# Moving the final scaling of two layer norms from VectorE to ScalarE in a four-sequence decoder kernel

### What does this kernel compute?

```python
def _layernorm(x, axis=-1, eps=1e-05):
    m = jnp.mean(x, axis=axis, keepdims=True)
    v = jnp.var(x, axis=axis, keepdims=True)
    return (x - m) / jnp.sqrt(v + eps)
...
        qp = jax.nn.elu(q) + 1.0
        kp = jax.nn.elu(k) + 1.0
        kv = jnp.einsum('bhsd,bhse->bhde', kp, v)
        z = jnp.einsum('bhsd,bhd->bhs', qp, kp.sum(axis=2))[..., None]
        attn = jnp.einsum('bhsd,bhde->bhse', qp, kv) / (z + EPS)
...
        def step(state, inp):
            d, b, c, u = inp
            dA = jnp.exp(d[..., None] * A)
            state = state * dA + (d * u)[..., None] * b[:, None, :]
            y = jnp.einsum('bdn,bn->bd', state, c)
            return (state, y)
        state0 = jnp.zeros((Bsz, d_inner, d_state), x.dtype)
        _, ys = jax.lax.scan(step, state0, (dt_t, B_t, C_t, u_t))
        y = jnp.moveaxis(ys, 0, 2)
        y = y + D[None, :, None] * x
        y = y * silu(z)
...
    x = _layernorm(x + _L0_attn_ref(x, ...), axis=-1)
    x = _layernorm(x + _L0_xattn_ref(ctx_1024, x, ...), axis=-1)
    x = _layernorm(x + _L0_ffn_ref(x, ...), axis=-1)
    x = _layernorm(x + _L1_attn_ref(x, ...), axis=-1)
    x = _layernorm(x + _L1_xattn_ref(x, ctx_1024, ...), axis=-1)
    x = _layernorm(x + _L1_ffn_ref(x, ...), axis=-1)
```

### What was edited?

`ln_last` on VectorE, (x - mean) * rstd, gives way to `ln_last_act` on ScalarE, an activation Identity with scale rstd and bias -mean * rstd, for both norms of the first stage, except the second norm of the last sequence. GpSimd computes the bias in one more 128x1 instruction per tile behind the power. ScalarE's last steps stand in units 28 to 31 (first norm) and 3 and 5 of the next sequence (second norm), where VectorE's stood in 27 to 30 and 2 and 4.

```diff
--- before.py
+++ after.py
@@ -111,7 +111,7 @@
         rsum = sb("rsum", [P, 2, D])
         st6 = sb("st6", [P, 2, 8])
         mv = sb("mv", [P, 2, 2])
-        rstd = sb("rstd", [P, 2, 2])
+        rstd = sb("rstd", [P, 2, 4])
         mhalf = sb("mhalf", [P, 16])
         shared_end = sb.at
 
@@ -124,6 +124,7 @@
         ln_moments = sem("ln_moments")
         ln_eps = sem("ln_eps")
         ln_rstd = sem("ln_rstd")
+        ln_shift = sem("ln_shift")
         ln_out = sem("ln_out")
         stored = sem("stored")
         a_full = sem("a_full")
@@ -263,6 +264,18 @@
             pool.tensor_scalar(rstd[:, k, 1:2], mv[:, k, 1:2], LN_EPS, None, ALU.add).then_inc(ln_eps, 1)
             pool.wait_ge(ln_eps, START + T + 1)
             pool.tensor_tensor(rstd[:, k, 0:1], rstd[:, k, 1:2], mhalf[:, 0:1], ALU.pow).then_inc(ln_rstd, 1)
+
+        def ln_pool_shift(pool, T, k, S):
+
+            ln_pool(pool, T, k)
+            pool.wait_ge(ln_rstd, START + T + 1)
+            hold(pool)
+            pool.tensor_scalar(rstd[:, k, 2:3], mv[:, k, 0:1], rstd[:, k, 0:1], -1.0, ALU.mult, ALU.mult).then_inc(ln_shift, 1)
+
+        def ln_last_act(act, S, k, dst):
+
+            act.wait_ge(ln_shift, START + S + 1)
+            act.activation(dst, rsum[:, k, :], ACT.Identity, scale=rstd[:, k, 0:1], bias=rstd[:, k, 2:3]).then_inc(ln_out, 1)
 
         def ln_last(dve, T, k, dst):
 
@@ -1265,6 +1278,15 @@
                 act.wait_ge(sp_s, START + after(c, 2, 2))
                 act.activation(one_e[:, :, :], one_e[:, :, :], ACT.Ln).then_inc(sp_l, 1)
 
+            def last(c, t):
+
+                act.wait_ge(stored, STORED0 + 16 * c)
+                ln_last_act(act, 8 * c + t, t % 2, x1[:, t, :])
+
+            def last_gated(c, t):
+
+                ln_last_act(act, 8 * c + 4 + t, t % 2, xo[:, t, :])
+
             def gate_x1(c):
 
                 act.wait_ge(ln_out, START + after(c, 8, 4))
@@ -1323,6 +1345,14 @@
                             if U == 24 and more:
                                 plus_one(c + 1, 0)
                         else:
+                            if U == 3 and c:
+                                last_gated(c - 1, 0)
+                                last_gated(c - 1, 1)
+                            if U == 5 and c:
+                                last_gated(c - 1, 2)
+                                last_gated(c - 1, 3)
+                            if U in range(28, 32):
+                                last(c, U - 28)
                             if U == 3:
                                 key(c, 0)
                             if U in (5, 6):
@@ -1724,10 +1754,6 @@
                 d, _ = full("out", c, t)
                 ln_first(dve, after(c, 8, t), t % 2, after(c, 8, max(0, t - 1)), d[:, :], xc[:, c % 2, t, :])
 
-            def last(c, t):
-                dve.wait_ge(stored, STORED0 + 16 * c)
-                ln_last(dve, after(c, 8, t), t % 2, x1[:, t, :])
-
             def gated(c):
 
                 for et in range(KI):
@@ -1770,15 +1796,9 @@
                     if U == 1 and c:
                         first_gated(c - 1, 0)
                         first_gated(c - 1, 1)
-                    if U == 2 and c:
-                        last_gated(c - 1, 0)
-                        last_gated(c - 1, 1)
                     if U == 3 and c:
                         first_gated(c - 1, 2)
                         first_gated(c - 1, 3)
-                    if U == 4 and c:
-                        last_gated(c - 1, 2)
-                        last_gated(c - 1, 3)
                     if U == 3:
                         key(c, 0)
                     if U in (5, 6):
@@ -1810,8 +1830,6 @@
                         add_relu(c + 1)
                     if U in range(26, 30):
                         first(c, U - 26)
-                    if U in range(27, 31):
-                        last(c, U - 27)
             gated(B - 1)
             first_gated(B - 1, 0)
             for t in range(1, NT):
@@ -2158,19 +2176,20 @@
             for c in range(B):
                 for U in range(NU):
                     if U in (29, 30, 31):
-                        ln_pool(pool, after(c, 8, U - 29), (U - 29) % 2)
+                        ln_pool_shift(pool, after(c, 8, U - 29), (U - 29) % 2, 8 * c + U - 29)
                     if U == 0 and c:
-                        ln_pool(pool, after(c - 1, 8, 3), 1)
+                        ln_pool_shift(pool, after(c - 1, 8, 3), 1, 8 * (c - 1) + 3)
                     if U in (4, 6) and c:
-                        ln_pool(pool, after(c - 1, 8, U), 0)
-                        ln_pool(pool, after(c - 1, 8, U + 1), 1)
+                        ln_pool_shift(pool, after(c - 1, 8, U), 0, 8 * (c - 1) + U)
+                        ln_pool_shift(pool, after(c - 1, 8, U + 1), 1, 8 * (c - 1) + U + 1)
                     if U == 8 and c:
                         store_chunk(0, c - 1)
                     input_of(c, U)
                 if c + 1 < B:
                     for et in range(KI):
                         inputs(c + 1, et)
-            for t in range(3, 8):
+            ln_pool_shift(pool, after(B - 1, 8, 3), 1, 8 * (B - 1) + 3)
+            for t in range(4, 8):
                 ln_pool(pool, after(B - 1, 8, t), t % 2)
             store_chunk(0, B - 1)
```

### Where does the old version spend its time?

One profiled execution on the slowest core, in us unless ns is written; L12 is line 12 of the kernel. 1 busy time (PEld: TensorE's weight loads), 2 busy tenths in 40 slices (PEclk: granted clock), 3 DMA queues, 4 the chain that ended last, 5 costly groups with the idle time before them and its releaser, 6 DMA issues. The chain is left out here.

```text
span 2867.7 us, 29360 instructions
## 1 busy us (share of the span) xinstructions
PE 2611.8 (91%) x9682; PEld 1648.7 (57%) x9682; DVE 2025.8 (71%) x4017; ACT 1171.1 (41%) x2107; POOL 653.0 (23%) x569
## 2 busy tenths in 40 slices
PE   6998898899699788899899999999999998999998
PEld 2343433434278544666666665666566664588886
DVE  4889899899966377788857887688858886232322
ACT  4453543635333112555535554455535554021111
POOL 2445454456301355111101110111111110000000
PEclk8999999999899899999999999999999998999999
DMA  4112111112301211333333222322322214200000
GB/s 146 52 45 81 53 66 59 53 37 81 125 30 50 76 34 70 131 103 103 121 89 121 74 74 83 109 85 74 92 85 100 85 56 159 72 1 30 30 15 15
DMA packets 90785, 212.46 MB, mean 74 GB/s; under 512 B 9990, under 2 KB 34822, under 8 KB 86540
## 3 DMA queue, kind: packets, MB, share of 16 engines
q1 hardware_dynamic: 81324, 178.26, 19.2%
q0 software_dynamic: 5472, 21.01, 1.9%
q10 hardware_dynamic: 3840, 11.34, 1.1%
HBM read 164.11 MB, written 46.47 MB: 73 GB/s over the span
## 5 line engine op out<-in xcount | busy, mean ns | idle before, releaser
L2153 POOL TENSOR_TENSOR h<-du,Bb 128x1024 f32<-128x1024 f32 x128 | 312.1, 2440 | 239.4 <-DVE h L1698 235.9
L1693 DVE TENSOR_TENSOR_SCAN h<-bank,h 128x512 f32<-128x512 f32 x256 | 299.9, 1207 | 32.4 <-ACT bank L1300 24.8
L1300 ACT ACTIVATE bank<-dt,A 128x512 f32<-128x512 f32 x256 | 175.6, 690 | 322.4 <-DVE h L1693 321.5
L1482 ACT ACTIVATE p<-bank,sm,rq 128x512 f32<-128x512 f32 x256 | 199.1, 778 | 245.1 <-DVE sm L2068 245.1
L2231 POOL TENSOR_TENSOR rq<-rq,mhalf 128x4 f32<-128x4 f32 x64 | 69.4, 1084 | 795.1 <-DVE rq L2022 795.1
L263 POOL TENSOR_SCALAR rstd<-mv 128x1 f32<-128x1 f32 x96 | 29.7, 310 | 949.9 <-DVE mv L257 949.9
L656 PE MATMUL bank<-pT,v 128*128 128x512 f32 x512 | 239.2, 611 | 2.7 <-ACT pT L1191 2.7
L656 PE MATMUL bank<-kr,q 128*128 128x512 f32 x512 | 233.6, 599 | 0.0
L870 PE MATMUL bank<-h,ident 128*128 128x512 f32 x256 | 147.3, 658 | 55.0 <-DVE h L1698 54.4
L995 PE MATMUL bank<-x_hi,wxq_s 128*128 128x512 f32 x512 | 188.9, 450 | 6.5 <-DVE x_lo L2043 6.5
L1978 DVE COPY_PREDICATED val<-msk,val 128x258 f32<-128x258 int32 x448 | 173.9, 451 | 28.2 <-DVE val L1978 0.5
(11 more groups left out here) (239 smaller groups left out, 5555.7 us busy)
## 6 DMA issues: line engine op xcount, KB each, us to landing
wxq_s<-wq_dram SPq DMA_DIRECT2D x48, 512.0 KB, 4.4
Bb<-bc_dram SPq DMA_DIRECT2D x32, 512.0 KB, 3.7
Cb<-bc_dram SPq DMA_DIRECT2D x32, 512.0 KB, 3.6
x_dram<-xo POOLq DMA_DIRECT2D x16, 1024.0 KB, 4.7
xc<-x_dram SPq DMA_DIRECT2D x16, 1024.0 KB, 5.3
woh<-in_Wo SPq DMA_DIRECT2D x64, 256.0 KB, 2.7
wxv_s<-wkv_dram SPq DMA_DIRECT2D x12, 1024.0 KB, 5.8
wxk_s<-wkv_dram SPq DMA_DIRECT2D x12, 1024.0 KB, 7.7
```

Of the source, the lines that this page charges most:

```text
L1300: act.activation(bank[2 + n][:, :], dt[:, c % 2, et, :], ACT.Exp, scale=A[:, et, 2 * w + n:2 * w + n + 1]).then_inc(dA_ready, 1)
L1482: act.activation(p4[:, t, :], bank[4 + t][:, :], ACT.Exp, bias=sm4[:, 4 + t:5 + t], scale=rq[:, hh % 2, 1, t:t + 1], accum_out=sm4[:, 8 + ...
L1693: dve.tensor_tensor_scan(h[:, s, n, :], bank[2 + n][:, :], h[:, s, n, :], 0.0, ALU.mult, ALU.add).then_inc(scanned, 1)
L2153: pool.tensor_tensor(h[:, G % HR, :, :], du[:, et:et + 1, :].to_broadcast([P, 2, S]), Bb[:, w % 2, :, :], ALU.mult).then_inc(dBu_ready, 1)
```

### What were the times without the change?

| | |
|---|---|
| median of 3 executions | 2866.39 us (2860.24 to 2870.24) |
| the profiled execution's own time | 2869.41 us |
| its span in the profile | 2867.7 us |
| busy in the span | TensorE 2611.8 us (91%), VectorE 2025.8 (71%), ScalarE 1171.1 (41%), GpSimd 653.0 (23%) |
| busy from 245 to 370 us (first stage) | TensorE 111.62 of 125 us, VectorE 113.84, ScalarE 60.34, GpSimd 60.78 |
| busy from 410 to 540 us (first stage) | TensorE 115.08 of 130 us, VectorE 118.22, ScalarE 57.07, GpSimd 68.09 |
| busy from 580 to 710 us (first stage) | TensorE 117.09 of 130 us, VectorE 125.47, ScalarE 55.35, GpSimd 77.47 |

### Did it help?

The edit hardly moved the run time (-0.3%).

| | before | after |
|---|---|---|
| median | 2868.47 us (16 runs) | 2861.27 us (16 runs) |
| range | 2860.24 to 2877.62 us | 2842.24 to 2866.66 us |
| ratio | | 0.997, 95% interval 0.9957 to 0.9984 |
| span of the profiled execution | 2867.7 us | 2854.0 us |

The account below looks back on a forecast made before the run. VectorE was taken to set the first stage's pace (91 to 96% busy), with TensorE close behind at 89%. Pairs -10.5, borders +3 and last sequence -2 made about -10 us: 2856 us, range 2842 to 2869 us.

Parts of the forecast that it names:

- The term of the pairs: Second norm's pairs take 3.0 us instead of 1.1; of 6 us for each of three sequences 3.5 count, 10.5 us.
- the first norm: At the border, VectorE comes some 3 us earlier but then waits for ScalarE's exponentials, as it already does for 2.24 us.
- The borders: At each of three borders between sequences the chain through ScalarE's queue comes 1 us later, plus 3 us in all.
- The last sequence: The last sequence has no projections behind it and keeps about 2 us of gain.

### Why was the prediction right, and where it missed?

The change is worth -0.3% (ratio 0.997, interval 0.9957 to 0.9984, about -8.6 us), and the forecast was -10 us, from 2866 to 2856 us. The measured median of 2861 us lies in the range of 2842 to 2869 us; the medians before and after differ by 7.2 us. That the sum holds is in part luck: the pairs brought some 3.5 us more than forecast, and the first norm with the borders and the last sequence some 3.7 us less.

**The main cause.** The whole gain comes from the second norm: its six pairs of last steps, taken out of units 2 and 4 of three sequences. From unit 1 to unit 5 each of these sequences is 4.8 us shorter, 14.4 us in all. With only these 12 steps on ScalarE the kernel was 0.9951 of the time before (0.9934 to 0.9969), about 14 us faster. The pairs were dear because they stood behind VectorE's product with C: the end of that product set off GpSimd's next product of 2.5 us, and the pair's second step could not finish before that was over, so the pair took 3.04 us, from 258.99 to 262.03 us. VectorE's product and GpSimd's in the kernel before:

```profile
256.91 2.16 DVE L1698 TENSOR_TENSOR h<-h,Cb 128x1024 f32<-128x1024 f32 x1
...
259.21 2.52 POOL L2153 TENSOR_TENSOR h<-du,Bb 128x1024 f32<-128x1024 f32 x1 [1.23 <-DVE h L1698]
```

With the pairs left on VectorE and put ahead of the product with C, nothing else changed, the kernel was 0.9946 of the time before (0.9925 to 0.9967), about 15 us faster. So it is the place of the steps, more than their number on VectorE, that cost the time: a pair put earlier gave back 2.1 us, and a pair taken away 2.9 us, of which the new GpSimd instruction took 0.46 us. The Trainium skill, "SBUF — State Buffer", section "Who interferes with whom", states that VectorE's second pair of ports is also GpSimd's, that this pair is an exclusive lock, and that a VectorE instruction with two SBUF inputs contends with a GpSimd instruction that reads SBUF. The trace agrees: the product with C, with both inputs in SBUF, ended 1.1 us behind GpSimd's product wherever the two met and took 1.2 us otherwise, while the scans, with one input in PSUM, took 2.3 us for almost every pair, beside GpSimd's work as well as alone.

**The term of the pairs: right mechanism, too small.** The forecast saw that the pairs took 3.0 us because of GpSimd's product, but kept only 3.5 us of 6 for each sequence, because TensorE would take the rest. At unit 5 the gain was 4.8 us in each sequence, and at unit 26 about 14 us in all three, where 10.5 were forecast. TensorE had not only the 2.03 us of idle time that the forecast counted. Behind that gap its granted clock fell (0.66 from 265 to 270 us) and eight matmuls took 5.38 us; after the change there is no gap, the clock reads 1.00 from 262 to 287 us and the same matmuls take 3.60 us. In the next sequence the gap was 3.70 us and the matmuls took 6.27 us before and 3.67 us after; in the last the gap was 3.71 us. These are stretches of the second and third sequence, first in the kernel before, then in the changed one:

```profile
265.00:270.00 5.00, 3.81 (x5) 1.70 (x6) 4.64 (x9) 0.00 (x0) 1.66 (x4) 0.66 0.33 105
...
448.00:453.00 5.00, 4.28 (x5) 1.85 (x6) 4.64 (x9) 0.00 (x0) 2.12 (x5) 0.50 0.31 105
```

```profile
267.00:272.00 5.00, 5.00 (x19) 2.69 (x18) 4.79 (x7) 2.49 (x5) 2.07 (x2) 1.00 0.16 53
...
449.00:454.00 5.00, 5.00 (x19) 2.64 (x19) 4.93 (x6) 2.88 (x5) 2.36 (x1) 1.00 0.07 13
```

The columns are the stretch, its length, the busy times of TensorE, weight load, VectorE, ScalarE and GpSimd, and then the granted clock. VectorE's wait for TensorE at the first convolution step grew only from 0.83 to 1.66 us, and in the third sequence not at all (1.73 and 1.56 us). What did eat into the pairs was the shift, the new 128x1 instruction on GpSimd that makes the bias: the product with C in units 2 and 4 took 0.46 us longer each time.

**The step that failed: the first norm.** The forecast let VectorE reach the border "some 3 us earlier" and lose it there to ScalarE. Counted from unit 26, it came to unit 30 0.7 to 0.9 us *later* in each sequence, 3.4 us in all, and left unit 31, where the wait of 0.84 us for the fourth tile and its step are gone, only 0.5, 1.4 and 1.4 us earlier at the three borders. The first three removed steps had been almost hidden: after the mean and variance GpSimd adds, takes the power and then makes its product of 2.35 us, and VectorE's product with C ends 1.1 us behind that, whether a last step stands before it or not. Of the 2.2 us for which these steps were busy, about 0.5 us a sequence came back (units 26 to 30 grew by 1.4 us a sequence with the shift alone and by 0.9 us with the change). The row of the step showed 0.55 us of busy time, but the waiting it sheltered stood as a longer duration in the row of the product with C (1.8 to 2.2 us instead of 1.2) and not as idle time. Into this chain of GpSimd the change put the shift. With the shift alone added to the kernel before, and its result not used, the product with C ended about 0.46 us later for each of the first three tiles, units 26 to 30 of the four sequences grew by 5.6 us, and the kernel took 1.0019 of the time before (1.0001 to 1.0037). The forecast gave no price to that instruction in these units.

**The borders: forecast 3 us, measured about 2 us, cause partly open.** Forecast: 1 us later at each of three, after VectorE's early arrival. From unit 30 to unit 0 they changed by -0.6, +1.6 and +1.0 us. In two kernels whose programs at the borders are those of the kernel before (only the second norm's steps on ScalarE; only the pairs put earlier) the same stretches changed by -0.4 and -2.2, by +0.8 and +0.6, and by 0.0 us both, so only the +1.0 us of the third is clear of variation. ScalarE's Silu came 8.8 us behind the fourth tile's mean and variance instead of 6.4 us, behind the shift (0.26 us and a wait of 0.21), the last step (0.81), two value copies (1.06) and the table load (1.28); before the change the copies and the table load had run during the wait. With the copies moved ahead of the last step, in one execution, the Silu came 7.8 us behind at the first border, 1.0 us earlier, and unit 0 ended 0.9 us earlier; at the two later ones nothing moved, since the second copy then waited 2.48 us for TensorE. So at the first border the copies were about 1.0 us of the 2.4 us; how the rest divides between ScalarE's queue and GpSimd's chain was not separated.

**The last sequence.** Forecast -2 us, measured +0.2 us (0.7 later in units 26 to 30, 0.5 back in unit 31), for the same reason as in the first norm.

With only the first norm on ScalarE the stretch of the trace from unit 26 of the first sequence to unit 31 of the fourth grew by 4.6 us (with the whole change it shrank by 9.3 us, with the second norm alone by 14.0 us), though the times alone (0.9995, 0.9979 to 1.001) show only that nothing was gained. So by the trace half of the change earns 14 us and the other half gives back near 5; the times show the first (-14 us) and do not show the second. The forecast reached the right sum with 10.5 us for the first and 1 us of loss for the second.

### What carries over to other kernels?

Before a step is moved off the busiest engine, look at what the next instruction on that engine waits for: if a neighbour's duration is longer than its usual value, as with 2.2 us for a product that takes 1.2 us elsewhere, the step may stand in a shadow. Here the removal of three such steps, 2.2 us of work, was worth 0.5 us, and one small instruction put into the neighbouring engine's chain cost its full 0.46 us each time. If the step itself is longer than usual (3.0 us for a pair of 1.1 us), moving it by one place on its own engine can be worth most of what moving it away is (12.5 against 14.4 us here). A change of two parts is best run as two kernels as well, since a gain of 14 us and a loss of 5 look like one gain of 9.

### What did the runs show of the hardware?

A wait of VectorE for GpSimd at their common access to SBUF does not appear as idle time: it is inside the duration, up to 2.58 us for a step of 0.55 us and 3.33 us for a product of 1.22 us.

An idle time of TensorE of 2.0 to 3.7 us in the first stage was followed by a granted clock of 0.66 and 0.50 of the full 2.4 GHz over the next 5 us, so that eight matmuls took 5.4 and 6.3 us instead of 3.6. A delay that began on VectorE so lengthened the work of TensorE behind it as well. The clock did not fall behind every such gap: in the kernel before, TensorE also stood idle for 2.37 us until 199.67 us, and the clock read 1.00 from 200 to 205 us.

The changed kernel's profile also holds a stretch of granted clock 0.53 from 170 to 187 us, with TensorE busy all through it, at a place where the kernel before had 1.00; it cost that execution 6.5 us. The profiled executions of the pairs put earlier and of the copies moved show it at the same place (0.57 from 170 to 187 us), those of the kernel before and the three other experiments do not; all programs are the same up to there, and no run tells what brings it about. The stretch in the changed kernel, then in the kernel before:

```profile
170.00:187.00 17.00, 17.00 (x20) 5.24 (x20) 9.15 (x8) 9.63 (x16) 4.68 (x2) 0.53 0.10 35
...
170.00:187.00 17.00, 16.88 (x37) 6.11 (x36) 13.57 (x12) 15.22 (x24) 7.31 (x4) 1.00 0.10 35
```
